# Attention probabilities transposed by DMA instead of TensorE, with V transposed once at the head of the stage

## What was changed

The transposes of the probabilities leave TensorE: ScalarE issues one transposing DMA per step (128 x 512 bf16, `ptr`) on its own queue, into one of four buffers `pt`; `pb` has four buffers too. V's blocks (32 per tile) are transposed by TensorE in four banks at the head of the stage and copied by VectorE in four copies of 1024 (`vtr`, `vcp`). PV of step j comes one step later. The expert products of a step stand together; two more stand ahead of the last PV, taken from the seven ahead of the third norm's transposes, which become five. The evictions of PV come later by a step on both engines.

```diff
-A_WIN, A_ABV, A_WOUT, A_T2, A_S0, A_WO, A_T3, A_GATE = 2, 4, 8, 1, 3, 2, 7, 2
-A_ATT = 34
+A_WIN, A_ABV, A_WOUT, A_T2, A_S0, A_WO, A_T3, A_GATE = 2, 4, 8, 1, 3, 2, 5, 2
+A_PV = 2
+A_ATT = 34 + A_PV
...
-    pb = [F2[:, i * 512:(i + 1) * 512] for i in range(3)]
-    ptv = [F2[:, 1536 + i * 768:1536 + (i + 1) * 768] for i in range(2)]
+    pb = [F2[:, i * 512:(i + 1) * 512] for i in range(4)]
+    pt = [F2[:, 2048 + i * 512:2048 + (i + 1) * 512] for i in range(4)]
...
+        def vtr(t, p):                                  # TensorE
...
+            for q in range(8):
+                mm = pe.transpose(bkb[2 + p % 2][:, q * 128:(q + 1) * 128],
+                                  vt[:, (8 * p + q) * 128:(8 * p + q + 1) * 128], idb[:, :])
+            mm.then_inc(p_vt, 1)
+
+        def pv(t, j):
+            if j % 4 == 0:
+                pe.wait_ge(v_vt, t * 4 + j // 4 + 1)
+            pe.wait_ge(s_pt[j % 4], 16 * (t * 4 + j // 4 + 1))
+            if j >= 2:
+                pe.wait_ge(v_o, t * 16 + j - 1)
+                pe.wait_ge(a_o, t * 16 + j - 1)
...
             for j in range(16):
                 if j + 2 < 16:
                     score(t, j + 2)
+                if j < 2:
+                    vtr(t, 2 + j)
                 if t >= 1:
-                    ec(t, 1)
...
-                pe.wait_ge(g_pn, t * 16 + j + 1)
...
-                for g in range(4):
-                    mm = pe.transpose(bb[:, g * 128:(g + 1) * 128],
-                                      pb[j % 3][:, g * 128:(g + 1) * 128], idb[:, :])
-                mm.then_inc(p_ptv, 1)
-                if t >= 1:
-                    ec(t, 1)
+                    ec(t, 2)
                 elif j < 8:
                     wout(1, j)
...
+                if j >= 1:
+                    pv(t, j - 1)
+            if t >= 1:
+                ec(t, A_PV)
+            pv(t, 15)
...
+        def ptr(t, j):                                  # ScalarE
+            s.wait_ge(g_pn, t * 16 + j + 1)
+            if j >= 4:
+                s.wait_ge(p_o, t * 16 + j - 3)
+            s.dma_start(out=pt[j % 4].rearrange("p (g n) -> p g n", n=128), in_=pb[j % 4],
+                        transpose=True).then_inc(s_pt[j % 4], 16)
+
         def att(t):
             for j in range(16):
                 s.wait_ge(v_mx, t * 16 + j + 1)
-                if j >= 3:
-                    s.wait_ge(p_ptv, t * 16 + j - 2)
+                if j >= 4:
+                    s.wait_ge(s_pt[j % 4], 16 * (t * 4 + j // 4))
...
-                if j >= 2:
-                    oev(t, j - 2)
+                if j >= 1:
+                    ptr(t, j - 1)
+                if j >= 3:
+                    oev(t, j - 3)
...
+        def vcp(t, p):                                  # VectorE
+            v.wait_ge(p_vt, t * 4 + p + 1)
+            v.tensor_copy(vtt[:, p * 1024:(p + 1) * 1024], bkb[2 + p % 2]).then_inc(v_vt, 1)
...
-                v.tensor_copy(ptv[j % 2][:, :], bkb[2 + j % 2][:, 0:768]).then_inc(v_ptv, 1)
```

More of the change, by code:

```diff
@@ L110, in build_program @@
     vt = R3[:, 0:2048].bitcast(BF16)
+    vtt = R3[:, 2048:4096].bitcast(BF16)
     ub = R3
@@ L139, in build_program @@
     p_t2, p_wdn, p_wup, p_wq = sem("p_t2"), sem("p_wdn"), sem("p_wup"), sem("p_wq")
-    p_s, p_ptv, p_o, p_wo = sem("p_s"), sem("p_ptv"), sem("p_o"), sem("p_wo")
+    p_s, p_vt, p_o, p_wo = sem("p_s"), sem("p_vt"), sem("p_o"), sem("p_wo")
+    s_pt = [sem(f"s_pt{i}") for i in range(4)]
     p_t3, p_gate, p_ec = sem("p_t3"), sem("p_gate"), sem("p_ec")
@@ L146, in build_program @@
     v_st2, v_nm2, v_t2, v_k, v_vd = sem("v_st2"), sem("v_nm2"), sem("v_t2"), sem("v_k"), sem("v_vd")
-    v_mx, v_rs, v_ptv, v_o, v_u = sem("v_mx"), sem("v_rs"), sem("v_ptv"), sem("v_o"), sem("v_u")
+    v_mx, v_rs, v_vt, v_o, v_u = sem("v_mx"), sem("v_rs"), sem("v_vt"), sem("v_o"), sem("v_u")
     v_nb3, v_t3, v_gm, v_gt = sem("v_nb3"), sem("v_t3"), sem("v_gm"), sem("v_gt")
@@ L323, in pnorm @@
             gp.tensor_tensor(
-                pb[j % 3][:, :].rearrange("p (g n) -> p g n", n=128),
-                pb[j % 3][:, :].rearrange("p (g n) -> p g n", n=128),
+                pb[j % 4][:, :].rearrange("p (g n) -> p g n", n=128),
+                pb[j % 4][:, :].rearrange("p (g n) -> p g n", n=128),
                 sml[:, RS + (j % 2) * 4:RS + (j % 2) * 4 + 4].rearrange("p (g o) -> p g o", o=1)
@@ L579, in score @@
             mm.then_inc(p_s, 1)
+        def vtr(t, p):
+            if p == 0:
+                pe.wait_ge(a_vv, t * 8 + 8)
+                pe.wait_ge(v_vd, t * 8 + 8)
+            if p >= 2:
+                pe.wait_ge(v_vt, t * 4 + p - 1)
+            for q in range(8):
[9 more added lines that the diff above has]
+                pe.wait_ge(a_o, t * 16 + j - 1)
+            bo = bk[4 + j % 2]
+            for g in range(4):
+                gp = 2 * j + g // 2
+                mm = pe.matmul(bo[:, g * 128:(g + 1) * 128], vtt[:, gp * 128:(gp + 1) * 128],
+                               pt[j % 4][:, g * 128:(g + 1) * 128], start=True, stop=True)
+            mm.then_inc(p_o, 1)
         def att(t):
@@ L587, in att @@
             score(t, 1)
+            vtr(t, 0)
+            vtr(t, 1)
             if t >= 1:
@@ L592, in att @@
                     score(t, j + 2)
+                if j < 2:
+                    vtr(t, 2 + j)
                 if t >= 1:
-                    ec(t, 1)
-                if j == 0:
-                    pe.wait_ge(a_vv, t * 8 + 8)
-                    pe.wait_ge(v_vd, t * 8 + 8)
-                if j >= 2:
-                    pe.wait_ge(v_ptv, t * 16 + j - 1)
-                pe.wait_ge(g_pn, t * 16 + j + 1)
[L601 to L604, removed]
-                for g in range(4):
-                    mm = pe.transpose(bb[:, g * 128:(g + 1) * 128],
-                                      pb[j % 3][:, g * 128:(g + 1) * 128], idb[:, :])
-                mm.then_inc(p_ptv, 1)
-                if t >= 1:
-                    ec(t, 1)
+                    ec(t, 2)
                 elif j < 8:
                     wout(1, j)
[L613 to L622, removed]
+                if j >= 1:
[3 more added lines that the diff above has]
+            pv(t, 15)
         def wo(t):
@@ L831, in att @@
                 s.wait_ge(v_mx, t * 16 + j + 1)
-                if j >= 3:
-                    s.wait_ge(p_ptv, t * 16 + j - 2)
+                if j >= 4:
+                    s.wait_ge(s_pt[j % 4], 16 * (t * 4 + j // 4))
                 for g in range(4):
-                    r = s.activation(out=pb[j % 3][:, g * 128:(g + 1) * 128],
+                    r = s.activation(out=pb[j % 4][:, g * 128:(g + 1) * 128],
                                      in_=bk[j % 2][:, g * 128:(g + 1) * 128], func=AF.Exp,
@@ L851, in att @@
                         ln1_app(t + 1, j - 11)
-            oev(t, 14)
-            oev(t, 15)
+            ptr(t, 15)
+            for j in range(13, 16):
+                oev(t, j)
         def ln3_first():
@@ L1085, in att @@
             smax(t, 1)
+            vcp(t, 0)
+            vcp(t, 1)
             ec(t, 1)
@@ L1090, in att @@
                     smax(t, j + 2)
+                if j < 2:
+                    vcp(t, 2 + j)
                 ec(t, 1)
@@ L1114, in att @@
                 ec(t, 1)
[L1115 to L1118, removed]
+                if j >= 1:
+                    oev(t, j - 1)
+            ec(t, A_PV)
+            oev(t, 15)
         def wo(t):
@@ L1234, in dve_prog @@
                 for b in range(NB):
-                    ec(t, 1)
+                    if b < A_T3 - 2:
+                        ec(t, 1)
                     xu(t, (b,))
-                ec(t, A_T3 - 2 - NB)
             else:
```

## What the kernel has to compute

```python
x = x + linear_recurrence(layernorm(x))          # W_in, W_alpha, W_beta, W_v, scan, W_out
x = x + ffn(layernorm(x))

def ffn(x):                                      # b, t = 8, 4096; H = 16 heads of 64
    h = rmsnorm(x, gamma1)
    q = (h @ Wq + bq).reshape(b, t, H, HD)
    kv = ((h @ Wdown + bdown) @ Wup + bup).reshape(b, t, H, 2 * HD)
    k, v = jnp.split(kv, 2, axis=-1)
    att = jnp.einsum('bthd,btgd->bthg', q, k) / np.sqrt(HD)   # 16 x 16, within one token
    att = jax.nn.softmax(att, axis=-1)
    out = jnp.einsum('bthg,btgd->bthd', att, v).reshape(b, t, D)
    x = x + (out @ Wo + bo)
    h2 = rmsnorm(x, gamma2)
    gate = jax.nn.softmax(h2 @ Wg + bg, axis=-1)              # 8 experts
    return x + jnp.einsum('btd,edf,bte->btf', h2, We, gate)
```

## Where the time went without the edit

| what | before |
|---|---|
| timed runs | 1952.69, 1977.21, 2305.27 us |
| the profiled execution (slowest core) | 1950.4 us on the page; 1950.6 us in the answers of the trace |
| all eight cores in the profile | 1940.5 to 1950.6 us |
| busy: TensorE / VectorE / ScalarE / GpSimd | 95% / 65% / 42% / 11% |
| chain that ended last | TensorE 86%, VectorE 4%, issue 4%, ScalarE 2%, DMA 2% |
| transposes of probabilities on TensorE (L606) | 512 in 51.7 us of busy time |
| copies of the transposed blocks on VectorE (L1101) | 128 in 68.3 us |
| PV matmuls (L619) | idle before them 28.5 us, 28.1 us of it ended by VectorE's copy |
| tile 1: last application of the third norm ends on ScalarE | 417.17 + 4.63 = 421.80 us |
| tile 1: TensorE begins that norm's transposes (after 7 expert products) | 424.62 us |
| one expert product, as successive ones start | about 1.73 us |

### Profiler output for the unedited kernel

How to read it: one execution, slowest core, us unless ns; L and a number is a source line. 1 busy time by engine, 2 the same in 40 slices (tenths; PEclk the granted TensorE clock), 3 DMA queues, 4 the chain that set the end, 5 groups by cost and what they waited for, 6 DMA issues and landing times.

```text
span 1950.4 us, 31199 instructions; the slowest of 8 cores (1940.5 to 1950.6 us)
## 1 busy us (share of the span) xinstructions
PE 1847.7 (95%) x10105; PEld 894.7 (46%) x10304; DVE 1276.7 (65%) x2229; ACT 813.6 (42%) x2233; POOL 220.7 (11%) x213
## 2 busy tenths in 40 slices
PE   4998569999999999999999999999999999999999
PEld 2443334544445544454444544454444544445444
DVE  2758658863678646886468746786467864587644
ACT  3446455521355343553435434444335534263200
POOL 4631211200002000120001100020000200011000
PEclk9999868999999999999999999999999999999999
DMA  8996974766363565436544384544745364633443
GB/s 277 342 334 132 131 136 120 189 168 237 130 186 118 155 233 166 137 131 193 196 151 152 109 259 151 158 146 123 246 166 151 117 191 158 170 109 130 143 153 136
DMA packets 98250, 332.97 MB, mean 171 GB/s; under 512 B 56480, under 2 KB 56480, under 8 KB 65056
## 3 DMA queue, kind: packets, MB, share of 16 engines
q1 hardware_dynamic: 92864, 284.04, 45.0%
q0 software_dynamic: 5232, 46.94, 10.7%
HBM read 303.97 MB, written 48.23 MB: 181 GB/s over the span
## 4 chain that ended last, share of the span: by engine, by line
PE 86%; DVE 4%; issue 4%; ACT 2%; DMA 2%; SPq 1%; DVEq 1%; POOL 1%; ACTq 0%; POOLq 0%
PE bank L395 42%; PE bank L454 15%; PE bank L436 5%; PE bank L540 5%; PE bank L638 5%; PE bank L486 5%; PE bank L619 2%; PE bank L576 2%; PE bank L606 1%; SPq L269 1%; PE bank L561 1%; PE bank L603 1%; DVE F L983 1%; PE bank L653 1%; DMA xs<-wall 1%
## 5 line engine op out<-in xcount | busy, mean ns | idle before, releaser
L395 PE MATMUL bank<-we,h2T 128*128 128x512 bf16 x3974 | 922.8, 379 | 9.6 <-DVE gat L1177 1.7
L950 DVE SCALAR_TENSOR_TENSOR xs<-bank,gat,xs 128x512 f32<-128x512 f32 x512 | 384.0, 750 | 351.6 <-PE bank L395 350.8
L395 PEld LDWEIGHTS bank<-we,h2T 128*128 128x128 bf16 x4096 | 387.0, 98 | 427.2 <-issue 11.1
L323 POOL TENSOR_TENSOR F<-F,sml 128x512 bf16<-128x512 bf16 x128 | 132.9, 1039 | 1415.4 <-DVE sml L1072 1415.4
L454 PE MATMUL bank<-F,wm 128*128 128x512 bf16 x1253 | 277.7, 380 | 4.2 <-ACT R L753 2.7
L835 ACT ACTIVATE F<-bank,sml 128x128 bf16<-128x128 f32 x512 | 181.2, 367 | 99.2 <-DVE sml L1064 98.2
L454 PEld LDWEIGHTS bank<-F,wm 128*128 128x128 bf16 x1280 | 125.4, 98 | 154.9 <-issue 5.3
L753 ACT ACTIVATE R<-bank,cpfs 128x512 f32<-128x512 f32 x64 | 43.9, 686 | 156.2 <-DVE F L983 122.5
L826 ACT ACTIVATE F<-bank 64x128 bf16<-64x128 f32 x224 | 61.2, 273 | 111.7 <-PE bank L619 109.5
L991 DVE SCALAR_TENSOR_TENSOR R<-R 128x512 f32<-128x512 f32 x64 | 48.0, 749 | 89.9 <-ACT R L759 89.9
L1045 DVE TENSOR_SCALAR kt<-bank,cphs 64x512 bf16<-64x512 f32 x128 | 89.6, 738 | 25.5 <-PE bank L561 23.1
(11 more groups left out here) (131 smaller groups left out, 1878.4 us busy)
## 6 DMA issues: line engine op xcount, KB each, us to landing
we<-wscr SPq DMA_DIRECT2D x128, 1024.0 KB, 5.8
wm<-wscr SPq DMA_DIRECT2D x84, 1024.0 KB, 5.4
wscr<-wall POOLq DMA_DIRECT2D x16, 1024.0 KB, 13.6
out<-xs SPq DMA_DIRECT2D x32, 512.0 KB, 7.8
xs<-wall POOLq DMA_DIRECT2D x14, 1024.0 KB, 9.8
xs<-x SPq DMA_DIRECT2D x7, 2048.0 KB, 8.7
we<-wall POOLq DMA_DIRECT2D x14, 1024.0 KB, 10.3
wscr<-wm SPq DMA_DIRECT2D x6, 1024.0 KB, 19.3
```

Of the source, the lines that this page charges most:

```text
L323: gp.tensor_tensor(pb[j % 3][:, :].rearrange("p (g n) -> p g n", n=128), pb[j % 3][:, :].rearrange("p (g n) -> p g n", n=128), sml[:, RS + ...
L395: mm = pe.matmul(b[:, :], hT[:, kc * 512 + tb * 128:kc * 512 + (tb + 1) * 128], we[ui % NE][:, kc * 512:(kc + 1) * 512], start=(kc == 0), ...
L950: v.scalar_tensor_tensor(dst, bk[6 + k % 2][:, :], gat[(t - 1) % 2][:, tb * 8 + e:tb * 8 + e + 1], dst, OP.mult, OP.add).then_inc(v_ec, 1)
```

## Forecast, written ahead of the run

TensorE was taken to bound attention in tiles 1 to 7, with DMA engines full or nearly full in tiles 0 and 1. 1952 - 25 + 5 + 12 + 8 = 1952 us, minus a little: 1950 us, range 1928 to 1988.

## On the chip

New time over old: 1.0346, so slower.

| what | before | after |
|---|---|---|
| median of the timed runs | 1976.53 us | 2033.65 us (2026.3 to 2043.45) |
| ratio to the kernel before | 1 | 1.0346, 95% interval 1.0273 to 1.0418: slower |
| profiled execution, slowest core | 1950.4 us | 2041.9 us (other cores from 1990.8 us) |
| attention of tile 0: first scores to output projection | 197.51 to 270.51: 73.0 us | 197.25 to 328.57: 131.3 us |
| attention of tile 1, the same | 323.32 to 398.72: 75.4 us | 378.65 to 509.01: 130.4 us |

(One of the four runs of before was disturbed, at 2305.27 us; the ratio leaves it out, the median does not.) The loss of the profiled execution lies in two stretches, +58 us and +55 us; six later tiles gain 19 us together, and the stretch between the two attentions gains 2.7 us. This is the slowest core; the seven others lose 33 to 54 us in tile 0's attention and 30 to 47 us in tile 1's.

A forecast was written before the change was run, and what follows sets the result against it.

The forecast's parts named there:

- The gain: Tiles 1 to 7: TensorE sheds four transposes a step, 16 steps x 0.22 = 3.5 us a tile, 25 us in seven.
- less 0.7 us: Third norm's transposes: TensorE arrives 3.5 us earlier, at 421.15 us, ScalarE ends at 421.80; 0.7 us a tile, 5 us in all.
- 25 - 5 = 20: Attention: 25 us saved on TensorE in seven tiles, 5 us given back at the third norm.
- a gain in tile 0 that the forecast had down as a loss: Tile 0's attention: uncovered landings and 21 us more ScalarE issue were put at +12 us.
- the landing in tiles 0 and 1: Attention of tiles 0 and 1: two to three times 4.7 us in full DMA engines, +12 us and +8 us.
- The slower case: Tile 0 takes 96 us instead of 64, tile 1 some 20 us longer: about 1992 us; slower by over 2%: 0.14.
- what VectorE's copies gave up in tile 0 would be lost again: Tile 0's attention: the saving on VectorE's copy is lost again; tile 0 put at +12 us.

## Looking back

### Why the prediction was wrong

**The main cause.** The change made attention wait for DMAs in the only two tiles in which GpSimd also converts the expert weights in the DMA engines. Transposes issued while such conversions ran landed after as much as 30.1 us, and TensorE stood still for 129.9 us in all. With 14 of the 16 conversions left out, the changed kernel took 1930.26 us instead of 2033.65, which is 0.9869 of the kernel before; the old kernel without them took 0.9995 of its time. So the conversions cost the new kernel some 5% and the old one nothing, although the old one ran the same ones with its DMA engines 0.98 busy in tile 0's attention: no DMA stood on its chain there.

**The gain was sized rightly.** The forecast was 3.5 us a tile less work for TensorE, less 0.7 us because the third norm has two expert products fewer to hide behind. A step fell from 4.23 to 3.91 us, the new wait at the third norm was 3.7 us over six tiles, and those six tiles together came out 19 us shorter, 3.2 us each. With the conversions out of both kernels the change was worth 24 us (1954.42 against 1930.26 us), where the forecast had 25 - 5 = 20; that these totals lie so close is in part luck, since the 24 us hold a gain in tile 0 that the forecast had down as a loss.

**The term that failed is the landing in tiles 0 and 1.** The prediction saw that the DMA engines were full there (shares 1.02 and 0.85) and multiplied the quiet landing of 4.7 us by two or three, which gave +12 and +8 us. Measured: landings up to 30.1 us, a median of 19.7 us in tile 0's attention and 12.8 us in tile 1's, and +58 and +55 us. In tile 1 the median lay within the forecast's two to three times; the four landings that stopped TensorE there, 15.5 to 20.4 us, did not, and no term stood for the clock that falls when TensorE stops. A share of busy time says that the engines are taken; it doesn't say for how long a newcomer waits. That could have been read from the transfers that take them: a conversion landed 13.6 us after its issue at the median in the profile before and 20.5 us in tile 0, and after the change transposes beside two conversions and no other load landed within about 1 us of the second one's landing (262.3 to 263.2 us against 262.1). The slower case that the prediction named, 15 to 20 us of landing and with four buffers a step each (20 + 5) / 4 = 6 us, had the right mechanism and was given 0.14; it too was short, since tile 0's step came to 131.3 / 16 = 8.2 us. With the landings that TensorE waited for in tile 0, 25.6 to 30.1 us, the same formula gives 7.7 to 8.8 us, so it was the landing that was too small in it.

**What the engines do.** In 24 us with two conversions under way the transposes moved 567 packets, about one transpose; in the next 4 us, with the conversions over, 1065. The Trainium skill, in "DMA: Bandwidth & Descriptors", section "Queues, rings and completion order", says that each DMA engine goes round its queues in turn and changes only at the end of a packet. The traces agree in the main: a conversion's data are 32 packets of 32 KB, which took about 4.9 us each, and a transpose's are 512 packets of 256 bytes. From 208.4 to 209.8 us 14 long packets and 15 short ones began, and in the next 3.4 us, with long ones under way, two and one. It isn't always one for one: from 213.2 to 214.9 us 16 long ones and 101 short ones began. With the conversions cut so that GpSimd's queue moved the same bytes in 37488 packets instead of 5232, the longest landing fell from 30.1 to 18.0 us and the kernel's time from 2033.65 to 2001.27 us, though the conversions themselves landed later (21.9 us at the median instead of 14.6). The length of the packets is a part only; the rest of the delay was not divided further.

**ScalarE's issue was a symptom.** Single issues on its queue took up to 19.8 us, which looks like a cause. With SyncE issuing the transposes of the two tiles the kernel still took 2028.16 us and TensorE waited 119.9 us for them. The Trainium skill, in the same page's section "Rules for kernel authors", says that spreading DMAs over several issuing engines gives no bandwidth, since all use the same 16 DMA engines. The one run with the transposes on another queue fits that.

**The clock added to it.** TensorE's granted clock in tile 1's attention fell from 1.00 to 0.82. After 13.92 us of standing still sixteen matmuls took 5.58 us there instead of 3.62; in tile 0, after 22 us of standing still, eight took 3.62 us instead of 1.89, as at the lower of its two levels, 1.2 GHz instead of 2.4. Tile 1's four long waits sum to 45 us, the loss there to 55 us, and TensorE was busy for 84.32 us in that stretch for what took 74.40 us without the conversions, when the clock of that stretch was 1.00 again.

**Tile 0 itself would have gained.** The prediction thought that what VectorE's copies gave up in tile 0 would be lost again, on ScalarE, which issues the DMAs. Without the conversions in both kernels, tile 0's attention took 62.5 us with the change (198.68 to 261.17) and 73.0 us without it (194.81 to 267.84); over all cores it was 62.0 to 66.6 against 71.7 to 73.3 us. PV's waits there were 28.1 us for VectorE's copies without the change, and 18.5 us for transposing DMAs with it.

### What to carry to other kernels

Before a step of a tight chain is moved to the DMA engines, look up for every stage what else is in them, and take as its landing not a multiple of the quiet one but at least the time from issue to landing of the longest transfers it will stand beside. A gain found in the steady tiles (3.2 us each) can be lost several times over in the first ones, where weights are still being prepared. Where the two had to meet, shorter pieces of the background transfer helped here by 32 of 103 us (2033.65 to 2001.27, against 1930.26 without conversions), and another issuing queue did not help. Moving the conversions to another stage, or issuing fewer at a time, was not tried.

### What the runs showed of the hardware that was not expected

A 128x512 transpose landed in 2.4 us at the least, and in 2.5 us at the median in tile 0's attention without conversions, about half the 4.7 us of the 128x1024 ones; beside two conversions it took 26.6 us, and beside two conversions and three expert loads 30.1 us. All seven long waits that were traced began with a transpose issued 0.13 to 0.19 us after a conversion, because GpSimd's list has the conversion right behind the scaling that releases the transpose. It was not this closeness that made them late: a transpose issued 8.1 us after a conversion, and 2.8 us after the second (at 244.63 us), landed at 263.2 us, 0.9 us behind the one issued 8.0 us before it.
